# The offsets of an attention pipeline: moved one step earlier, their stabiliser in another bank, and fewer waits

## The edit

The skew of every attention stage from Z on is one smaller, and so is the number of steps behind the last clip (11 for 12). The transposed maxima and the broadcast stabiliser go into the unused ends of the two banks of the maxima; they had been in the bank of the context. The diagonal tile `stabd` and its VectorE operation are gone: TensorE multiplies the stabiliser, broadcast as weights, by the identity. Both matmuls, the reduction and the three offset operations are now inside step j = 0, between other operations; GpSimd's four operations on the offsets stand in step j = 0 too, between `kh` and `kl`. Waits that the author takes to be implied by others are left out on all engines, in attention and in the feed-forward part; of those only some are shown here.

```diff
-ATT_SKEW, FFN_SKEW = 12, 15
+ATT_SKEW, FFN_SKEW = 11, 15
...
-    stabd = sb("stabd", [G * HEADS, G * HEADS])
...
-    MB, NB = 272, 256
-
-    Z, KQ, CT, NU, BK, PJ = 6, 7, 9, 10, 11, ATT_SKEW
+    MB, NB = HALF, 256
+
+    Z, KQ, CT, NU, BK, PJ = 5, 6, 8, 9, 10, ATT_SKEW
...
-            if j == 0 and there(t - 4, BATCH):
-                if due(t - CT):
-                    with apart(pe, t - CT) as count:
-                        pe.wait_ge(d["cbd"], 1)
-                        pe.wait_ge(d["cbd"], count)
-                with apart(pe, 4 * t) as count:
-                    pe.wait_ge(d["max"], 1)
-                    pe.wait_ge(d["max"], count)
-                nc.tensor.transpose(B_C[0:G * HEADS, MB:MB + S], mxk[:, :, :].rearrange("p b h -> p (b h)"),
-                                    ident[0:S, 0:S]).then_inc(p["mxT"], 1)
             if there(t, BATCH):
                 dash(t, 0)
             b = t - Z
             if there(b, BATCH):
-                pe.wait_ge(g["off"], b - (j - Z) % G + G)
-                if due(b):
-                    pe.wait_ge(a["z"], b)
-                if due(t - PJ):
-                    pe.wait_ge(a["rnT"], t - PJ if there(t - PJ - 1, BATCH) else BATCH)
+                if (j - Z) % G == 0:
+                    pe.wait_ge(g["off"], b + G)
                 for n, lo in enumerate((0, KB)):
                     last = nc.tensor.matmul(B_T[0:KZ, n * S:(n + 1) * S], zt_all[:, b, lo:lo + KZ], identb[0:S, 0:S],
                                             start=True, stop=True)
...
+            if j == 0 and there(t - 4, BATCH):
+                with apart(pe, 4 * t) as count:
+                    pe.wait_ge(d["max"], 1)
+                    pe.wait_ge(d["max"], count)
+                nc.tensor.transpose(B_M[1][0:G * HEADS, MB:MB + S], mxk[:, :, :].rearrange("p b h -> p (b h)"),
+                                    ident[0:S, 0:S]).then_inc(p["mxT"], 1)
             if there(t, BATCH):
                 dash(t, 1)
...
-                if j == 0 and there(t - 4, BATCH):
-                    pe.wait_ge(d["stab"], 2 * i - 1)
-                if j == 1 and there(t - 5, BATCH):
-                    pe.wait_ge(d["off"], 3 * i)
                 pe.wait_ge(g["kl"], b + 1)
-                if due(b):
+                if due(b) and (isinstance(b, int) or (j - CT) % 4 in (1, 2)):
...
+            if j == 0 and there(t - 4, BATCH):
+                pe.wait_ge(d["stab"], i)
+                nc.tensor.matmul(B_M[0][0:S, MB:MB + G * HEADS], stab[:, :].broadcast_to([G * HEADS, S]),
+                                 ident[0:G * HEADS, 0:G * HEADS], start=True, stop=True).then_inc(p["stab"], 1)
             if there(t, BATCH):
...
-                pe.wait_ge(d["cbd"], b + 1)
-                pe.wait_ge(a["eq"], 2 * b + 2)
+                if isinstance(b, int):
+                    pe.wait_ge(d["cbd"], b + 1)
...
-            if j == 0 and there(t - 4, BATCH):
-                if there(t - CT, BATCH):
-                    pe.wait_ge(d["cbd"], t - CT + 1)
-                pe.wait_ge(d["stab"], 2 * i)
-                nc.tensor.matmul(B_C[0:S, MB:MB + G * HEADS], ones[0:G * HEADS, 0:S], stabd[:, :], start=True, stop=True)\
-                    .then_inc(p["stab"], 1)
-
...
-            if j == 0 and there(t - 4, BATCH):
-                if due(i):
-                    dve.wait_ge(p["mxT"], i)
-                nc.vector.reduce_max(stab[:, :], B_C[0:G * HEADS, MB:MB + S], AX).then_inc(d["stab"], 1)
-                if due(2 * i - 1):
-                    dve.wait_ge(d["stab"], 2 * i - 1)
-                nc.vector.tensor_scalar(stabd[:, :], ident[0:G * HEADS, 0:G * HEADS], stab[:, 0:1], None, ALU.mult)\
-                    .then_inc(d["stab"], 1)
-            if j == 1 and there(t - 5, BATCH):
-                grp = bass.ds(t - 5, G)
-                if due(t - 5):
-                    dve.wait_ge(g["off"], t - 5)
-                nc.vector.tensor_scalar(off0[:, :, :], dg_all[:, grp, :], -0.5, LN_1E4, ALU.mult, ALU.add)\
-                    .then_inc(d["off"], 1)
-                if due(3 * i - 2):
-                    dve.wait_ge(d["off"], 3 * i - 2)
-                nc.vector.tensor_tensor(off[:, :, 0, :], off0[:, :, 0:HEADS], mx_all[:, grp, 0:HEADS], ALU.subtract)\
-                    .then_inc(d["off"], 1)
-                if due(i):
-                    dve.wait_ge(p["stab"], i)
-                nc.vector.tensor_tensor(off[:, :, 1, :], off0[:, :, HEADS:2 * HEADS],
-                                        B_C[0:S, MB:MB + G * HEADS].rearrange("p (b h) -> p b h", b=G), ALU.subtract)\
-                    .then_inc(d["off"], 1)
             if there(t, BATCH):
                 maxima(t, j, i, 0)
             b = t - BK
...
+            if j == 0 and there(t - 4, BATCH):
+                if there(t, BATCH):
+                    dve.wait_ge(p["dash"], 4 * t + 2)
+                else:
+                    dve.wait_ge(p["mxT"], i)
+                nc.vector.reduce_max(stab[:, :], B_M[1][0:G * HEADS, MB:MB + S], AX).then_inc(d["stab"], 1)
             if there(t, BATCH):
                 maxima(t, j, i, 1)
+            if j == 0 and there(t - 4, BATCH):
+                dve.wait_ge(d["dg"], t)
+                nc.vector.tensor_scalar(off0[:, :, :], dg_all[:, bass.ds(t - 4, G), :], -0.5, LN_1E4, ALU.mult, ALU.add)\
+                    .then_inc(d["off"], 1)
             b = t - BK
             if there(b, BATCH):
                 u = (j - BK) % 2
                 num = B_R[0:S, NB:NB + HH * RP].rearrange("p (n x) -> p n x", x=RP)[:, :, 0:2 * R1]\
                     .rearrange("p n (w r) -> p n w r", w=2)
                 dve.wait_ge(d["rden"], b + 1)
-                if due(b - 1):
-                    dve.wait_ge(p["rnT"], b - 1)
                 nc.vector.tensor_tensor(rn[u][:, :].rearrange("p (n w r) -> p n w r", n=HH, w=2), num[:, :, :, 0:NY],
                                         rden[u][:, :].rearrange("p (n w r) -> p n w r", w=2, r=1).broadcast_to([S, HH, 2, NY]),
                                         ALU.mult).then_inc(d["rn"], 1)
+            if j == 0 and there(t - 4, BATCH):
+                if due(3 * i - 2):
+                    dve.wait_ge(d["off"], 3 * i - 2)
+                nc.vector.tensor_tensor(off[:, :, 0, :], off0[:, :, 0:HEADS], mx_all[:, bass.ds(t - 4, G), 0:HEADS], ALU.subtract)\
+                    .then_inc(d["off"], 1)
             b = t - CT
             if there(b, BATCH):
                 dve.wait_ge(p["ctx"], b + 1)
-                if due(b - 1):
-                    dve.wait_ge(p["num"], b - 1)
                 for w in range(2):
                     rows = slice(64 * w, 64 * w + 64)
                     last = nc.vector.reduce_sum(cbd[(j - CT) % 2][rows, :, w * R1:(w + 1) * R1],
                                                 B_C[rows, 0:HH * 3 * R1].rearrange("p (n w r) -> p n r w", n=HH, w=3), AX)
                 last.then_inc(d["cbd"], 1)
+            if j == 0 and there(t - 4, BATCH):
+                if there(t, BATCH):
+                    dve.wait_ge(p["dash"], 4 * t + 3)
+                else:
+                    dve.wait_ge(p["stab"], i)
+                nc.vector.tensor_tensor(off[:, :, 1, :], off0[:, :, HEADS:2 * HEADS],
+                                        B_M[0][0:S, MB:MB + G * HEADS].rearrange("p (b h) -> p b h", b=G), ALU.subtract)\
+                    .then_inc(d["off"], 1)
...
-            if j == 1 and there(t - 5, BATCH):
-                c = t - 5
+            b = t - KQ
+            if there(b, BATCH):
+                with apart(pool, 2 * b + 2) as count:
+                    pool.wait_ge(a["ek"], 1)
+                    pool.wait_ge(a["ek"], count)
+                if due(b - 1):
+                    with apart(pool, b - 1) as count:
+                        pool.wait_ge(p["ctx"], 1)
+                        pool.wait_ge(p["ctx"], count)
+                nc.gpsimd.tensor_copy(kh[(j - KQ) % 2][:, :], kf[(j - KQ) % 2][:, :]).then_inc(g["kh"], 1)
+            if j == 0 and there(t - 4, BATCH):
+                c = t - 4
                 z = zt_all[:, bass.ds(c, G), :].rearrange("p b (w c) -> p b w c", w=2)
                 if due(3 * i):
...
-            b = t - KQ
-            if there(b, BATCH):
-                with apart(pool, 2 * b + 2) as count:
-                    pool.wait_ge(a["ek"], 1)
-                    pool.wait_ge(a["ek"], count)
-                if due(b - 1):
-                    with apart(pool, b - 1) as count:
-                        pool.wait_ge(p["ctx"], 1)
-                        pool.wait_ge(p["ctx"], count)
-                nc.gpsimd.tensor_copy(kh[(j - KQ) % 2][:, :], kf[(j - KQ) % 2][:, :]).then_inc(g["kh"], 1)
...
-                pe.wait_ge(a["tile"], 3 * groups(i, j, SC) + 3)
-                pe.wait_ge(d["conv"], 3 * groups(i, j, SC) + 3)
+                if s == 0:
+                    pe.wait_ge(a["tile"], 3 * groups(i, j, SC) + 3)
+                    pe.wait_ge(d["conv"], 3 * groups(i, j, SC) + 3)
...
```

(64 more changed lines are left out.)

## The computation

```python
def softmax_kernel(data, proj, is_query):
    data_dash = jnp.einsum('bhsd,md->bhsm', data_normalizer * data, proj)
    diag = 0.5 * data_normalizer ** 2 * jnp.sum(data * data, axis=-1, keepdims=True)
    if is_query:
        stab = jnp.max(data_dash, axis=-1, keepdims=True)
    else:
        stab = jnp.max(data_dash, axis=(-2, -1), keepdims=True)
    return ratio * (jnp.exp(data_dash - diag - stab) + EPS)
...
qp = softmax_kernel(q, proj, is_query=True)
kp = softmax_kernel(k, proj, is_query=False)
k_sum = jnp.sum(kp, axis=2)
d_inv = 1.0 / jnp.einsum('bhsm,bhm->bhs', qp, k_sum)
ctx = jnp.einsum('bhsm,bhsd->bhmd', kp, v)
out = jnp.einsum('bhsm,bhmd,bhs->bhsd', qp, ctx, d_inv)
...
h = h + attention(layernorm(h))
h = h + ffn(layernorm(h))
```

## Baseline

| what | value |
|---|---|
| time, median of 3 runs | 694.77 us |
| profiled execution | 694.79 us, its span 693.0 us |
| busy share of the span | TensorE 92%, VectorE 81%, ScalarE 71%, GpSimd 44% |
| busy from 200 to 260 us (attention alone) | TensorE 59.62 us, VectorE 58.49, ScalarE 47.56, GpSimd 39.71 |
| busy from 380 to 400 us (both pipelines) | TensorE 13.41 us, VectorE 11.97, ScalarE 8.70, GpSimd 2.84 |
| busy from 500 to 600 us (feed-forward alone) | TensorE 97.24 us, VectorE 81.58, ScalarE 76.44, GpSimd 32.02 |
| starts of VectorE's addition into `h_all` (L996), two ordinary attention steps | 236.71, 240.64 us |

### Its profile

One profiled execution on the slowest core, in us unless ns is written; L12 is line 12 of the kernel. 1 busy time (PEld: TensorE's weight loads), 2 busy tenths in 40 slices (PEclk: granted clock), 3 DMA queues, 4 the chain that ended last, 5 costly groups with the idle time before them and its releaser, 6 DMA issues.

```text
span 693.0 us, 20302 instructions
## 1 busy us (share of the span) xinstructions
PE 635.3 (92%) x5460; PEld 498.8 (72%) x5460; DVE 563.9 (81%) x1809; ACT 493.8 (71%) x1633; POOL 302.3 (44%) x513
## 2 busy tenths in 40 slices
PE   5899289999999999999988689999999999999996
PEld 2554136777777777777866568888888888888874
DVE  1689788999999999999967658878888888888653
ACT  3899117877777777777866447777777777777774
POOL 2234505666666666666675123333333333333220
PEclk9999656999999999999999989999999999999999
DMA  5420000000000000000000000000000000000001
GB/s 124 108 70 5 0 1 1 2 3 0 0 0 0 0 0 0 0 0 0 3 2 1 1 0 19 24 19 21 22 22 22 22 22 22 20 20 22 25 28 34
DMA packets 19829, 11.90 MB, mean 17 GB/s; under 512 B 10222, under 2 KB 19496, under 8 KB 19788
## 3 DMA queue, kind: packets, MB, share of 16 engines
q1 hardware_dynamic: 18848, 11.23, 6.0%
q10 hardware_dynamic: 940, 0.17, 0.2%
HBM read 5.15 MB, written 6.14 MB: 16 GB/s over the span
## 4 chain that ended last, share of the span: by engine, by line
PE 48%; DVE 18%; issue 10%; ACT 8%; POOL 1%; DVEq 1%; POOLq 0%; ACTq 0%
PE bank L725 7%; PE bank L843 7%; PE bank L831 4%; PE bank L1225 3%; PE bank L740 3%; PE bank L733 3%; ACT f_prob L1292 3%; PE bank L796 2%; DVE mxk L928 2%; PE bank L778 2%; PE bank L1176 2%; PE bank L816 2%; PE bank L1237 2%; PE bank L1202 2%; DVE f_q0c L1405 2%
## 5 line engine op out<-in xcount | busy, mean ns | idle before, releaser
L1045 POOL TENSOR_TENSOR kl<-kf,kh 125x768 f16<-125x768 f32 x64 | 105.1, 1642 | 9.4 <-POOL kh L1039 0.2
L1469 POOL TENSOR_TENSOR f_rstd<-f_vare,neg_half 125x1 f32<-125x1 f32 x64 | 35.4, 554 | 138.6 <-DVE f_vare L1379 138.6
L1292 ACT ACTIVATE f_prob<-bank,f_nmax 125x125 f32<-125x125 f32 x192 | 67.4, 361 | 18.5 <-DVE f_nmax L1373 18.5
L870 ACT ACTIVATE qf<-bank 128x375 f32<-128x375 f32 x128 | 62.2, 486 | 24.7 <-PE bank L740 24.4
L863 ACT ACTIVATE kf<-bank 125x384 f32<-125x384 f32 x128 | 63.0, 493 | 20.5 <-PE bank L733 19.6
L1039 POOL CAST kh<-kf 125x768 f16<-125x768 f32 x64 | 52.8, 824 | 55.7 <-PE bank L796 46.8
L928 DVE TENSOR_REDUCE mx_all<-bank 125x384 f32 (+1 forms) x128 | 69.3, 547 | 1.0 <-PE bank L725 0.4
L928 DVE TENSOR_REDUCE mxk<-bank 125x6 f32<-125x384 f32 x128 | 65.6, 553 | 4.2 <-PE bank L725 2.4
L843 PE MATMUL bank<-w_vo,rnT 84*125 84x192 f32 x256 | 58.0, 350 | 1.1 <-ACT rnT L912 1.1
L984 DVE TENSOR_REDUCE cbd<-bank 64x90 f32<-64x270 f32 x128 | 55.2, 432 | 1.1 <-PE bank L796 0.2
L1255 ACT ACTIVATE f_zTh<-bank 128x250 fp32r<-128x250 f32 x64 | 24.4, 381 | 41.9 <-PE bank L1160 41.9
(11 more groups left out here) (220 smaller groups left out, 2105.6 us busy)
## 6 DMA issues: line engine op xcount, KB each, us to landing
out<-h_all SPq DMA_DIRECT2D x64, 93.8 KB
xg<-in_x SPq DMA_DIRECT2D x16, 195.3 KB
f_w<-in_f_w SPq DMA_DIRECT2D x1, 304.0 KB
f_w<-in_f_w SPq DMA_DIRECT2D x2, 152.0 KB
wqk_a<-in_wq SPq DMA_DIRECT2D x1, 144.0 KB
wqk_a<-in_wk SPq DMA_DIRECT2D x1, 144.0 KB
wv_a<-in_wv SPq DMA_DIRECT2D x1, 144.0 KB
projb<-in_projb SPq DMA_DIRECT2D x1, 144.0 KB
```

The costliest lines, as they stand in the source:

```text
L870: nc.scalar.activation(qf[u % 4][:, 3 * half:3 * half + 3, 0:S], B_X[half][:, 0:3 * S].rearrange("p (n s) -> p n s", n=3), ACT.Exp).then_i ...
L1045: nc.gpsimd.tensor_tensor(kl[(j - KQ) % 2][:, :], kf[(j - KQ) % 2][:, :], kh[(j - KQ) % 2][:, :], ALU.subtract).then_inc(g["kl"], 1)
L1292: last = nc.scalar.activation(prob[u][:, e, :], B_S[0:S, e * S:(e + 1) * S], ACT.Exp, bias=nmax[u][:, e:e + 1], accum_out=den[u][:, e:e + 1])
```

## Expected

In attention TensorE and VectorE were both taken as full (59.62 and 58.49 of 60 us). 694.8 + 2.5 (groups) - 3 (one step less) - 2 (waits) = 692.3 us, 8 times in 10 between 686 and 698.

## Measured

Slower: a run takes 1.3% more time than it did.

The changed kernel takes 703.81 us (703.58 to 704.13), the kernel before 694.77 us (693.33 to 695.86); the ratio is 1.013, with a 95% interval of 1.011 to 1.015. The profiled execution has a span of 701.4 us against 693.0 us.

What follows compares the result with a forecast made beforehand.

Steps and rivals of the forecast that it cites:

- the price of the groups: Attention, per group of four clips: 1.6 us extra against 1.42, over 14 groups 2 to 3 us more.
- My strongest case for slower: Attention: late offsets stall TensorE 1.0 us on top of 0.9 for step j = 0, waits bring nothing; 697 us.
- The stall in step j = 1: Attention: TensorE waits for GpSimd's late offsets 0.8 to 1.0 us in each step j = 1, VectorE behind it.
- Step j = 0: Attention step with the stabiliser and offset operations: 0.7 us of extra where there were 0.87.
- One step less: Pipeline's fill and last interleaved step, mostly latency, where VectorE waits 3.29 us for the projection: 3 us saved.
- The waits: Waits left out, over some 64 feed-forward steps at 30 to 50 ns: 2 us saved.

## Looking back

### Why the prediction was wrong

I forecast 692.3 us, faster; the kernel takes 703.8 us against 694.8. The main cause is TensorE's stall for the offsets in step j = 1 of every group of four clips, and the lower clock behind some of these stalls. With the pipeline's skews put back by one and all else left as changed, the kernel took 678.7 us, 25.1 us less; with the skews as changed and two of GpSimd's four offset operations left out, 682.6 us, 21.2 us less. From the trace, the stall makes step j = 1 5.11 us long where the ordinary step is 3.82, 1.29 us in each of 12 groups, 15 us; four of these steps last another 1.5 us each, 6 us, at half the clock.

The step of the prediction that failed is the price of the groups: I put 2 to 3 us more on attention, and the part of the span with attention alone grew by 12.8 us. Of these about 6 are the lower clock, which stood nowhere in my sum; about 6 come from groups of 17.63 us against 17.15, where I had forecast 0.18 us more; the last 1 us is not a loss, as the part so cut holds one more of the long steps j = 0 than in the kernel before. My strongest case for slower had the same hole, and ended at 697 us.

- **The stall in step j = 1.** The prediction named it and its cause rightly: GpSimd's chain of 1.92 us under a deadline. Its size was wrong. I took 0.8 to 1.0 us, and TensorE was idle for 1.34. The chain was ready 0.86 us after the start of the addition that ends the step before, near the 0.8 I worked out, and it took another 0.15 us to the first transpose; but TensorE had come to it 0.32 us ahead of the addition, where I had put it at about the same moment. I had read its lead at the end of one step j = 1 of the old trace, 0.06 us. At the end of step j = 0, the one that counts here, TensorE's transposes started 0.49 us behind the addition in the same trace (249.85 against 249.36 us), so that this lead depends on the work and the waits of the step, and the change alters both.
- **The clock.** I had not thought of it. TensorE's granted clock was 1.00 through attention before; in the changed kernel it falls to 0.50 for 3.4 us behind four of the gaps, and each such step is 6.6 us long. What sets these four apart from the other eight, no run shows. The Trainium skill, TensorE: Matmul & The Clock Gate, section HAM oscillation, tells of waits that throttle TensorE again and again, there in a kernel that waits 3 to 5 us for DMA each time. The trace agrees that waits can do this; it differs in their length, as 1.33 us were enough here, and eight others of that length passed at full clock.
- **Step j = 0.** I estimated 0.7 us of extra where there had been 0.87; it was 1.06 over the new ordinary step. The first offset operation lasted 0.67 us in place of 0.20, since it starts while GpSimd converts the keys. With that operation moved ahead of GpSimd's, step j = 0 fell from 4.88 to 4.51 us, none of the steps j = 1 in attention alone had the lower clock, and the kernel took 692.2 us. The Trainium skill, SBUF — State Buffer, section SBUF: two separate sides, says that GpSimd and some VectorE operations share a pair of ports under an exclusive lock, and the one that comes second blocks until the other's instruction is over. The trace agrees: the operation started 0.23 us after GpSimd's and ended 0.08 us behind it.
- **One step less.** I counted 3 us for the last step's latency. In the kernel with the halved chain, the parts ahead of the first and behind the 50th addition are 0.4 and 1.7 us shorter than in the one with the skews put back, so it is about 2 us; three kernels with the same skews differ in these parts by 1.5 and 1.1 us, so this size is rough.
- **The waits.** I took 2 us, all from feed-forward, at 30 to 50 ns a step, for which I had no row. With the feed-forward waits alone left out the kernel took 693.5 us beside 695.3, 1 to 2 us. But I gave attention nothing, and TensorE's waits there, put back into the kernel with the old skews, cost 4.5 us, by 0.6 us in each step j = 0.
- **What the sum missed in the change's favour.** The ordinary step fell from 3.93 to 3.82 us, and without the stall a group takes 16.1 us against 17.15. So the new places of the stabiliser and of the offset operations and the fewer waits together were worth 16.6 us (678.7 against 695.3), far more than I gave them. The waits that were put back one set at a time account for up to 8 of these; how the rest divides, and what made the ordinary step shorter, stays open. One number, the skew of the stage that reads the offsets, took this gain and 9 us more.

### What to carry to other kernels

When a producer's chain crosses three engines, write down when its last operation ends and when the reader wants it, both as times within one period of the pipeline, and do it with the reader's own lead over the others, which the change may move. Taking a step out of the pipeline saves its latency once; if a deadline is missed for it, the stall is paid in every period. A change of several parts is best taken apart at the skew: here the other parts together were a gain of 16.6 us, although one of them, the place of the first offset operation, cost some 5 us with the skews as changed.

### What the runs showed of the hardware

- A gap of 1.3 us on TensorE can be followed by half the clock for 3.4 us, with a step 1.5 us longer; it was so behind four of 12 gaps of the same length. With the first offset operation moved ahead, the 12 gaps of 1.16 us passed at full clock, and a later one of 0.97 us did not. The length of the gap alone doesn't decide it.
- VectorE's tensor-by-scalar operation on fp32 in SBUF (125x96) took 0.20 us alone and 0.48 to 0.73 us beside a GpSimd conversion of 0.82 us, ending just after it; another one (125x192) took 0.37 us alone and 1.74 beside a GpSimd operation of 1.64 us. VectorE's scaling of `rn` and reduction into `cbd`, which read PSUM, took 0.32 and 0.88 us beside the same conversion and away from it.
- Waits for what has long been done are not free in a full pipeline: putting back those of TensorE in attention cost 4.5 us of 680, part of it through a VectorE operation that then met GpSimd's for longer. Those of ScalarE and VectorE made 1.7 us, which is not clear of noise.
